# Graph attention in front of cosine diffusion: the attention products as packed f16 pairs instead of f32, with part of the side work on other engines

### What does this kernel compute?

```python
def gat(X, A, W, b, a_s, a_r):            # X (4096, 128), A (4096, 4096) of 0 and 1
    H = X @ W.T + b
    s = H @ a_s
    r = H @ a_r
    e = leaky_relu(A * s + A * r.T, 0.2)
    att = softmax(where(A > 0, e, -9e15), axis=1)
    return att @ H

def diffusion(x, adj, alpha, beta):
    dis = clip(adj.sum(axis=1), 1.0) ** (-0.5)
    adj_norm = dis[:, None] * adj * dis[None, :]
    norms = maximum(norm(x, axis=-1), 1e-8)
    sim = x @ x.T / (norms[:, None] * norms[None, :])
    attn = softmax(beta * sim * adj, axis=1)
    return adj_norm @ x - x + sigmoid(alpha) * (attn @ x - x)

x = x + gat(relu(layernorm(x)), adj, W, b, a_s, a_r)
x = x + diffusion(relu(layernorm(x)), adj, alpha, beta)
```

### What does the change do?

The weights and G become pairs of f16 halves, and each f32 product of the attention becomes three f16 products (high with high, high with low, low with high). The weights' halves lie interleaved in one 32-bit word, and c is packed by three passes of ACT (`c_exp`) and one of VectorE (`low_c`), and then placed in PSUM (`place_c`), where `edge_weights` reads it; v is packed the same way (`pack_v`). H is kept in f32 in a part of the byte store that is not in use yet, and GpSimd makes G and its halves (three operations for each part), scaled by one bound for all features that is worked out from W and b. Counting the edges moves from VectorE to GpSimd, in 32-bit words. ACT normalises a chunk four groups later than before, after seventeen groups for the first. The accumulators of the attention move to three PSUM banks for each parity of the chunk, and the banks of the diffusion move with them.

```diff
-        gbuf = sb("gbuf", [P, T, A])
+        gbuf = sb("gbuf", [P, T, 2 * A], F16)
...
+        wk2 = flat(adj8[:, NT - T - 8:NT - T - 4, :]).bitcast(F32)
+        abs_w, bound, abs_b = (wk2[:, k * P:(k + 1) * P] for k in range(3))
+        H32 = flat(adj8[:, NT - T - 25:NT - T - 8, :]).bitcast(F32)[:, 0:T * A].rearrange("p (t a) -> p t a", a=A)
+        def c_full(q):
+            k = NT - 4 * (2 + q % (C - 1))
+            return flat(adj8[:, k:k + 4, :]).bitcast(F32)
...
-            return 4 * (c % 2)
+            return BK * (c % 2)
+        cbp = area(3)
+        D_BANKS = ((0, 1), (2, 6))
+        def deg_cols(fb):
+            return ps[:, fb + 2, 260:260 + R]
...
             pool.wait_ge(consts_ready, 6)
             pool.affine_select(out=ident[:, :], in_=ident[:, :], compare_op=ALU.not_equal, fill=1.0, base=0,
                                pattern=[[-1, P]], channel_multiplier=1).then_inc(consts_ready, 1)
+            def power(answer, dst, src, w):
+                pool.wait_ge(pow_asked, answer)
+                nc.gpsimd.tensor_tensor(dst[:, w], pow_in[:, src, w], half[:, w], ALU.pow).then_inc(pow_done, 1)
             chunk_cols = [slice(q * R, (q + 1) * R) for q in range(C)]
-            asks = [(rstd, 0, w) for w in chunk_cols]
-            for w in chunk_cols:
-                asks += [(dis, 1, w), (rstd, 0, w)]
-            asks += [(invn, 2, slice(0, T - R)), (invn, 2, chunk_cols[-1])]
-            for k, (dst, src, w) in enumerate(asks):
-                pool.wait_ge(pow_asked, k + 1)
-                nc.gpsimd.tensor_tensor(dst[:, w], pow_in[:, src, w], half[:, w], ALU.pow).then_inc(pow_done, 1)
+            for q in range(C):
+                power(POW_LN0[q], rstd, 0, chunk_cols[q])
+            pool.wait_ge(g_scaled, 1)
+            for part, (t0, t1) in enumerate(G_PARTS):
+                product, high = H32[:, t0:t1, 0:D], gbuf[:, t0:t1, 0:D]
+                pool.wait_ge(H_kept, -(-t1 // R))
+                nc.gpsimd.tensor_tensor(product, product, gj[:, t0:t1].unsqueeze(2).broadcast_to([P, t1 - t0, D]),
+                                        ALU.mult).then_inc(g_step, 1)
+                pool.wait_ge(g_step, 2 * part + 1)
+                nc.gpsimd.tensor_copy(high, product).then_inc(g_step, 1)
+                pool.wait_ge(g_step, 2 * part + 2)
+                nc.gpsimd.tensor_tensor(gbuf[:, t0:t1, A:A + D], product, high, ALU.subtract).then_inc(g_ready, 1)
+            def count_edges(c, k):
+                m = c * TP + k
+                pool.wait_ge(p_ready, 2 * m + 2)
+                if k == 1:
+                    wait(pool, degb_ready, c)
+                    before = adj_words[:, 2 * m - 2:2 * m, :]
+                else:
+                    pool.wait_ge(count_step, c * (TP - 1) + k - 1)
+                    before = degw
+                nc.gpsimd.tensor_tensor(degw, before, adj_words[:, 2 * m:2 * m + 2, :], ALU.add).then_inc(count_step, 1)
+            for c in range(C):
+                for k in range(1, TP):
+                    count_edges(c, k)
+                    if c >= 1 and k == 3:
+                        power(POW_DIS(c - 1), dis, 1, chunk_cols[c - 1])
+                    if c >= 1 and k == 5:
+                        power(POW_LN1(c - 1), rstd, 0, chunk_cols[c - 1])
+            power(POW_DIS(C - 1), dis, 1, chunk_cols[C - 1])
+            power(POW_LN1(C - 1), rstd, 0, chunk_cols[C - 1])
+            power(POW_NORM[0], invn, 2, slice(0, T - R))
+            power(POW_NORM[1], invn, 2, chunk_cols[C - 1])
         @block.scalar
...
             def c_exp(q):
                 act.wait_ge(s_psum, q + 1)
-                nc.scalar.activation(cb[:, q * CW:(q + 1) * CW], area(0 if q == 0 else 2), ACT.Exp, bias=col(C_MBS),
-                                     scale=-(1 - SLOPE)).then_inc(c_raw, 1)
+                if q == C - 1:
+                    act.wait_ge(c_ready, 1)
+                nc.scalar.activation(c_full(q), area(0 if q == 0 else 2), ACT.Relu, bias=col(C_PBS),
+                                     scale=1 - SLOPE).then_inc(c_step, 1)
+                act.wait_ge(c_step, 3 * q + 1)
+                nc.scalar.activation(c_full(q), c_full(q), ACT.Exp, scale=-1.0).then_inc(c_step, 1)
+                act.wait_ge(c_step, 3 * q + 2)
+                nc.scalar.activation(halves(cb[:, q * CW:(q + 1) * CW])[:, 1, :], c_full(q), ACT.Copy,
+                                     scale=P_SCALE * BELOW).then_inc(c_step, 1)
             GC = T // SLOTS
+            nc.scalar.activation(vj[:, :], H32[:, :, D], ACT.Exp, bias=col(C_M8R),
+                                 scale=1 - SLOPE).then_inc(vg_ready, 1)
+            nc.scalar.activation(gj[:, :], H32[:, :, D], ACT.Exp, bias=col(C_M2R), scale=SLOPE).then_inc(vg_ready, 1)
             c_exp(0)
-            nc.scalar.activation(gj[:, :], gbuf[:, :, D], ACT.Exp, bias=col(C_M2R), scale=SLOPE).then_inc(vg_ready, 1)
-            nc.scalar.activation(vj[:, :], gbuf[:, :, D], ACT.Exp, bias=col(C_M8R),
-                                 scale=1 - SLOPE).then_inc(vg_ready, 1)
             nc.scalar.activation(col(C_E0), col(C_NB), ACT.Exp).then_inc(scal_ready, 1)
             for q in range(1, C):
-                with act.Fori(3 * q - 1, 3 * q + 2) as g:
+                with act.Fori(2 if q == 1 else 5 * q - 5, 5 * q) as g:
                     keep(g)
                 c_exp(q)
...
                 if R - 1 in rows:
                     ins.then_inc(h1_ready, 1)
-            AHEAD = 5
-            with act.Fori(3 * C - 1, GC + AHEAD) as g:
+            AHEAD = 9
+            act.wait_ge(g_ready, len(G_PARTS))
+            with act.Fori(5 * C - 5, GC + AHEAD) as g:
                 keep(g)
-            act.wait_ge(g_ready, len(G_PARTS))
             for c in range(C - 1):
                 norm1(c)
-                with act.Fori((c + 1) * GC + AHEAD, min((c + 2) * GC + AHEAD, C * GC - 1)) as g:
-                    keep(g)
+                if c == 0:
+                    act.wait_ge(c_ready, C)
+                if c < C - 2:
+                    with act.Fori((c + 1) * GC + AHEAD, min((c + 2) * GC + AHEAD, C * GC - 1)) as g:
+                        keep(g)
             act.wait_ge(p_used, (C - 1) * T + THIRD_UNTIL)
             keep(C * GC - 1)
...
                 for t in (2 * k, 2 * k + 1):
                     n = c * T + t
                     pe.wait_ge(p_ready, 2 * k0 + n + 1)
+                    low, high = (halves(weights(n))[:, k, :] for k in range(HALVES))
+                    G = row(gbuf, 2 * k0 + t)
                     for r in range(R):
-                        mm = pe.matmul(acc(fb, r, A), weights(n)[:, r * P:(r + 1) * P], row(gbuf, 2 * k0 + t),
-                                       start=t == 0 and isinstance(k0, int) and r % BK == 0, stop=False,
+                        w = slice(r * P, (r + 1) * P)
+                        pe.matmul(acc(fb, r, A), high[:, w], G[:, 0:A],
+                                  start=t == 0 and isinstance(k0, int) and r % BK == 0, stop=False,
+                                  skip_group_check=True)
+                        pe.matmul(acc(fb, r, A), high[:, w], G[:, A:2 * A], start=False, stop=False,
+                                  skip_group_check=True)
+                        mm = pe.matmul(acc(fb, r, A), low[:, w], G[:, 0:A], start=False, stop=False,
                                        skip_group_check=True)
                     mm.then_inc(p_used, 1)
...
                                                   brow.unsqueeze(1).broadcast_to([P, n, A]), ALU.add)
                 ins.then_inc(H_kept, 1)
+            dve.wait_ge(w_loaded, 16 * 2)
+            pro.link(nc.vector.scalar_tensor_tensor(out=abs_b, in0=brow[:, 0:D], scalar=-1.0, in1=brow[:, 0:D],
+                                                    op0=ALU.mult, op1=ALU.max))
+            dve.wait_ge(l1_psum, 1)
+            pro.link(nc.vector.scalar_tensor_tensor(out=bound, in0=ps[:, 6, 0:D], scalar=H_MAX, in1=abs_b,
+                                                    op0=ALU.mult, op1=ALU.add))
+            pro.link(nc.vector.tensor_reduce(col(C_BND), bound, AX.X, ALU.max))
+            pro.link(nc.vector.tensor_scalar(col(C_BND), col(C_BND), TINY, None, ALU.max))
+            nc.vector.reciprocal(col(C_TAU), col(C_BND))
             dve.wait_ge(x_loaded[0], 16)
             statistics(0, 0)
...
-            nc.vector.tensor_tensor(col(C_MBS), col(C_AS), col(C_M8R), ALU.add).then_inc(shift_ready, 1)
+            nc.vector.tensor_tensor(col(C_PBS), col(C_AS), col(C_M8R), ALU.subtract).then_inc(shift_ready, 1)
             keep_last(*BANKS[2]).then_inc(H_kept, 1)
-            def scale_H(part):
-                t0, t1 = G_PARTS[part]
-                nc.vector.tensor_tensor(gbuf[:, t0:t1, 0:D], gbuf[:, t0:t1, 0:D],
-                                        gj[:, t0:t1].unsqueeze(2).broadcast_to([P, t1 - t0, D]), ALU.mult)
-                nc.vector.tensor_copy(gbuf[:, t0:t1, D], gj[:, t0:t1]).then_inc(g_ready, 1)
```

(153 more changed lines are left out.)

### Where does the old version spend its time?

One profiled execution on the slowest core, in us unless ns is written; L12 is line 12 of the kernel. 1 busy time (PEld: TensorE's weight loads), 2 busy tenths in 40 slices (PEclk: granted clock), 3 DMA queues, 4 the chain that ended last, 5 costly groups with the idle time before them and its releaser, 6 DMA issues.

```text
span 758.8 us, 19545 instructions
## 1 busy us (share of the span) xinstructions
PE 733.9 (97%) x7341; PEld 613.8 (81%) x7341; DVE 663.0 (87%) x987; ACT 557.3 (73%) x726; POOL 31.2 (4%) x25
## 2 busy tenths in 40 slices
PE   6899999999999988999999999999999999999996
PEld 6799999999999975888887777777777777777775
DVE  6698799899899897667677999999999999999997
ACT  4866653557557688777786888888888888888884
POOL 4000001002002003000000000000000000000000
PEclk9999999999999999999999999999999999999999
DMA  8688882888888600000000000000000000000000
GB/s 266 209 287 301 289 289 78 294 291 286 292 297 285 217 0 1 2 1 0 0 0 1 2 0 0 0 2 1 28 0 1 1 1 28 0 2 1 28 0 28
DMA packets 27097, 72.21 MB, mean 95 GB/s; under 512 B 2224, under 2 KB 10544, under 8 KB 27056
## 3 DMA queue, kind: packets, MB, share of 16 engines
q1 hardware_dynamic: 27056, 71.64, 28.4%
HBM read 69.54 MB, written 2.10 MB: 94 GB/s over the span
## 4 chain that ended last, share of the span: by engine, by line
PE 49%; DMA 20%; DVE 15%; ACT 9%; issue 5%; SPq 0%; DVEq 0%; POOL 0%; ACTq 0%
DMA stage<-adjT 20%; PE ps L710 17%; PE ps L673 11%; PE ps L725 6%; PE ps L723 6%; PE ps L726 6%; DVE stage L1138 5%; ACT adj L341 4%; DVE wt L1133 3%; PE ps L611 3%; ACT wt L434 1%; DVE wt L898 1%; DVE bst L784 1%; ACT adj L328 1%; DVE wt L1018 1%
## 5 line engine op out<-in xcount | busy, mean ns | idle before, releaser
L341 ACT ACTIVATE adj<-stage 128x1024 f32 (+1 forms) x128 | 134.1, 1055 | 78.5 <-DMA stage<-adjT 78.3
L710 PE MATMUL ps<-gbuf 128*128 128x512 f16 x768 | 186.5, 379 | 0.0
L723 PE MATMUL ps<-cbuf,stage 128*128 (+1 forms) x1024 | 182.3, 220 | 1.2 <-DVE stage L1138 1.2
L1133 DVE SCALAR_TENSOR_TENSOR wt<-ps,sc,adj 128x1024 f32<-128x1024 f32 x128 | 164.2, 1283 | 21.8 <-DVE stage L1138 13.0
L725 PE MATMUL ps<-cbuf,stage 128*128 (+1 forms) x1024 | 182.6, 222 | 0.0
L726 PE MATMUL ps<-cbuf,stage 128*128 (+1 forms) x1024 | 182.1, 219 | 0.0
L611 PE MATMUL ps<-gbuf,wt 128*128 (+1 forms) x1472 | 173.7, 276 | 2.0 <-DVE wt L898 1.8
L497 ACT ACTIVATE ps<-ps,sc 128x1024 f32<-128x1024 f32 x128 | 150.7, 1177 | 30.4 <-PE ps L710 30.1
L611 PEld LDWEIGHTS ps<-gbuf,wt 128*128 128x128 f32 x1472 | 168.7, 192 | 3.9 <-issue 2.8
L1138 DVE SCALAR_TENSOR_TENSOR stage<-wt,stage 128x1024 f16<-128x1024 f32 x128 | 155.6, 1216 | 2.2 <-ACT stage L503 2.2
L503 ACT ACTIVATE stage<-wt 128x1024 f16<-128x1024 f32 x128 | 135.3, 1057 | 27.8 <-PE ps L726 27.8
(11 more groups left out here) (106 smaller groups left out, 405.2 us busy)
## 6 DMA issues: line engine op xcount, KB each, us to landing
stage<-adjT SPq DMA_DIRECT2D x128, 512.0 KB, 5.8
res<-x SPq DMA_DIRECT2D x4, 512.0 KB, 6.9
out<-res SPq DMA_DIRECT2D x3, 512.0 KB, 3.2
out<-res SPq DMA_DIRECT2D x2, 256.0 KB, 2.3
adj<-params SPq DMA_DIRECT2D x1, 258.0 KB, 2.6
adj<-WT SPq DMA_DIRECT2D x1, 64.0 KB, 2.5
```

The lines of the kernel that those rows point to most:

```text
L341: nc.scalar.activation(adj8[:, g * SLOTS + s, :], stage[:, s, :], ACT.Copy, scale=EDGE).then_inc(adj_kept, 1)
L710: mm = pe.matmul(ps[:, 2 * par + f, :], hnT[:, a, bass.ds(t * P, P)], hnT[:, b, bass.ds(c * CW + f * 512, 512)], start=(a, b) == (0, 0), s ...
L723: pe.matmul(acc(4, r, A), hi, hp[:, t, 0:A], start=first and r % BK == 0, stop=False, skip_group_check=True)
L1133: nc.vector.scalar_tensor_tensor(out=wt[:, par, :], in0=area(par), scalar=col(C_E0), in1=adj8[:, n, :], op0=ALU.subtract, op1=ALU.mult).th ...
```

### How fast was the old version?

| | before |
|---|---|
| median of 3 runs | 764.11 us (763.22 to 765.08) |
| span of the profiled execution | 758.8 us |
| PE busy | 733.9 us (97%) |
| VectorE (DVE) busy | 663.0 us (87%) |
| ACT busy | 557.3 us (73%) |
| GpSimd (POOL) busy | 31.2 us (4%) |
| HBM read | 69.54 MB, in the first 265 us |

### What happened to the run time?

The edit cost 1.8% of the run time.

The kernel after takes 776.87 us (median of 4 runs, 775.95 to 778.05) against 764.38 us before: the ratio is 1.0184, with a 95% interval of 1.0157 to 1.0212. It is slower by 12.5 us, and the forecast was 753 us. The profiled execution has a span of 773.9 us, where the one before had 758.8 us.

What follows compares the result with a forecast made beforehand. The adjacency load was taken to set the pace to about 265 us; -13 (hole) + 2.4 (first passes) + 0.5 (bound) gave -10 to -11, perhaps -1 later: 753 us, 8 in 10 between 746 and 763.

Steps and rivals of the forecast that it cites:

- the others fit into the slots' reserve: In ACT's order: added passes over c after the first pair, about 1.06 us each, would not delay the adjacency load.
- both follow the load: In the attention: PE at about 1.3 us a tile and VectorE under 1.78 us would keep the load's pace.
- the load's hole: Adjacency load, 105 to 130 us: 13 us lost while ACT stood before the first normalisation; expected to go.
- PE's tile: Attention products on PE: a tile falls to about 1.3 us with f16 products; faster PE buys little itself.
- the price of the first pass: Start of the load: ACT's first added pair of passes delays it some 2.4 us, the features' bound perhaps 0.5 us.
- the sum: Whole kernel: -13 + 2.4 + 0.5, some -10 to -11 us, and perhaps -1 later.
- an earlier end of the load: Behind the last copy: ACT's halves and squares start the next stage as before, so an earlier load end passes through.
- The other side that was named: GpSimd's halves and counts late or slowing VectorE: 20 to 25 us lost, about 772 us; slower given 0.11.

### Why was the prediction wrong?

The forecast was 753 us, 11 us faster, and the kernel became 12.5 us slower, 776.9 against 764.4 us.

- **Main cause.** The change moved ACT's pass over the c of chunk 3 from behind group 10 to behind group 14 of the adjacency tiles (groups of four, counted from 0). ACT works in order and its copies wait for the load, so the pass ran at 127.1 us instead of 97.6 us. PE must not start chunk 1 before it, because that chunk's accumulators lie in the PSUM banks whose scores the pass reads. PE waited 16.9 us for the c of chunk 2 and 14.7 us for that of chunk 3, and VectorE, its buffers full, stood with it. With nothing but c put back at its old place the changed kernel took 748.8 us, 0.984 of the kernel before instead of 1.018, which is some 26 us less. With c of chunk 3 alone left late it took 778.6 us, and PE stood 29.5 us in one wait. What the late pass cost shows at the end of the attention: VectorE's last sum of counts began at 291.11 us, and at 264.24 us with c at its old place.
- **The step that failed: "the others fit into the slots' reserve" (ACT's later passes over c), and from it "both follow the load" (PE and VectorE).** The forecast priced the passes over c as work on ACT and asked only whether the staging slots could bridge them; the later place of two of them it put at nothing, without a reason. As work they did fit: at the old place, with the same passes, the load kept 277 to 301 GB/s from 80 to 160 us. What it did not ask is who waits for their result. The kernel before has the same wait in PE's order, but there PE lost only 0.6 us to the c of chunk 2 and nothing to that of chunk 3. Its rows are these: PE's wait, and ACT's pass over the c of chunk 3.

```profile
PE ps L578 <- ACT cbuf L369: 0.6, 1, 0.6
...
97.56 1.10 ACT L369 ACTIVATE cbuf<-ps,sc 128x1024 f32<-128x1024 f32 x1
```

  That pass ended at 98.66 us, and PE reached the first tile of chunk 1 at 100.02 us, 1.4 us later. A wait that the old profile shows as nothing was a deadline just met.
- **Right: what the stage is worth without that wait.** With c at its old place VectorE and PE keep pace with the load, some way behind it, and the time is 748.8 us, inside the range given. So 753 us was a fair forecast of this change without the later place of c, though two sizes in it were off and nearly cancel (below).
- **Right: the load's hole and the normalisation.** The hole between 105 and 130 us (138 GB/s before) was put down to ACT standing at the first normalisation, and it was forecast to go. (The forecast had the normalisation at 125.4 us; ACT's timeline has it begin at 124.26 us, after standing 13.21 us.) With c at its old place it is gone (296 GB/s); with the normalisation also put back it is there again (193 GB/s, ACT idle 11.6 us), and the time rises from 748.8 to 756.8 us. In the changed kernel itself the gain was lost: VectorE's statistics came so late after PE's wait that ACT idled 11.4 us at the later place too, and the hole came back between 130 and 160 us (169 GB/s).
- **Right: PE's tile.** From the start of one tile's first product at 67.21 us to the next tile's at 68.59 us it is 1.38 us in the changed kernel; the forecast said about 1.3.
- **Right: the price of the first pass.** The passes for the first chunk and the bound on the features were put at 2.4 + 0.5 us; the first copy behind them began at 37.6 us against 34.7 us before, 2.9 us later. The two added passes took 1.06 and 1.35 us.
- **Sizes that were off.** The load gained more than the sum said: with c at its old place the last copy ended at 246.1 us against 263.7 us before, 17.5 us sooner, where the sum had 10 to 11. Beside the hole, put at 13 us, the load also ran at 301 to 308 GB/s from 130 to 220 us, where it had run at 283 to 296 before; why was not tried. And an earlier end of the load does not pass through whole: VectorE's last sum of counts ended only 12 us sooner (265.5 against 277.5 us), 19.3 us behind the last copy where it had been 13.9. Its weights of the last tiles were no slower than before, 3.30 us a pair (one pair from 243.41 us, the next from 246.71 us) against 3.72 us (257.81 and 261.53 us); why it ended further behind the load was not tried. The two errors nearly cancel, so part of the agreement of 748.8 with 753 us is luck.
- **The other side that was named did not happen.** The forecast's slow case was that GpSimd's halves and counts come late or slow VectorE. VectorE's weights took 1.28 us a tile before and after, and VectorE waited 1.4 us in all for a count, once, at the end. And the f32 kernel, with no packed pairs and its counts on VectorE, lost 28 us by ACT's new order alone (789.9 against 761.4 us). The time on that side, 772 us, lies near the measured 776.9 us by chance: the mechanism was another.

### What carries over to other kernels?

When a change moves an instruction later in one engine's order, look for whoever waits for its result, and compare the instant at which it will now run with the instant at which that engine gets there; a wait of zero in the old profile says only that the deadline was met, not by how much. Buffers that two stages share, here two PSUM banks, are such deadlines even where the data are not needed yet. And two waits of one engine in a row are not worth their sum: the last one sets the start, so mending the first alone gave nothing.

### What did the runs show of the hardware that was not expected?

**TensorE's clock fell in the waits and came back late.** Five-microsecond stretches of the kernel after (columns as above):

```profile
75.00:80.00 5.00, 0.66 (x12) 0.48 (x9) 2.84 (x3) 2.29 (x3) 1.66 (x2) 1.00 0.88 284
80.00:85.00 5.00, 0.00 (x0) 0.00 (x0) 0.00 (x0) 4.03 (x4) 0.00 (x0) 0.53 0.92 327
85.00:90.00 5.00, 0.00 (x0) 0.00 (x0) 0.00 (x0) 2.92 (x4) 0.00 (x0) 0.50 0.91 318
...
95.00:100.00 5.00, 5.00 (x59) 4.00 (x58) 1.52 (x2) 3.73 (x4) 0.25 (x1) 0.76 0.70 234
100.00:105.00 5.00, 5.00 (x91) 5.00 (x88) 4.90 (x5) 2.63 (x3) 3.29 (x2) 1.00 0.91 315
```

The granted clock fell from 1.00 to 0.50 (1.2 of 2.4 GHz) with PE idle, and PE's first work after the wait ran at that level. The four f32 products that make a chunk's scores took 3.78 us from 92.58 us, where the four before them had taken 1.93 us at 1.00 (from 65.44 us). The f16 products behind them began 0.11 us apart up to 97.3 us and 0.06 us apart from then on. That is some 2.4 us lost to the clock behind the first wait, as an estimate from these spacings. The wait at chunk 1 cost the clock in the same way: 0.50 from 120 to 130 us. These losses are part of the loss that the waits made. Another fall to 0.50, from 40 to 45 us, is not, since the kernel with c at its old place shows it too. The kernel before showed 1.00 in every stretch that was read; its mean was 0.998, that of the kernel after 0.969.

**VectorE and GpSimd blocked each other only in some operations.** In the kernel after, a count on GpSimd that began at 73.11 us, while VectorE made the low halves of a c (72.94 us, both inputs in SBUF), took 2.29 us instead of its usual 1.28. With c at its old place, two of VectorE's small SBUF operations behind the last tiles took 0.60 us together without a count beside them (from 257.12 us) and 1.62 us when a count began during them (from 258.84 us, the count at 259.00 us). The weights, of whose two input tiles only the adjacency is read from SBUF (c is in PSUM), kept their mean of 1.28 us beside it. The Trainium skill, SBUF — State Buffer, "Who interferes with whom", says that a VectorE instruction with two SBUF inputs contends with a GpSimd instruction that reads SBUF, and one with at most one SBUF input, outside the modes that use two ports, does not. The trace agrees: 2.29 against 1.28 us in the first kind, 1.28 us with and without GpSimd in the second.
